# Last layernorm of a mixture-of-experts layer: from the sums of five experts, with late rows gathered and scattered

## What was changed

The plain adds stop after the fifth expert (`LATE = 5`). Then all sums so far are loaded, their statistics taken and the rows normalised and stored between the steps of experts 5 and 6 (counted from 0). For these two experts the sums of their own slots' tokens are gathered from HBM, their results added on VectorE, and the sums normalised tile by tile and scattered to the output over what the stores wrote. Expert 5's sums are also put back into `token_sums`, since expert 6 may hold the same tokens. Statistics and scales of the chunks are kept for all tiles, and the scales are taken in three groups of chunks. The core of the diff:

```diff
+LATE = EX - 2
...
-                sp.wait_ge(added, 16 * ST * EX)
+                sp.wait_ge(added, 16 * ST * LATE)
...
                 def down(e):
                     par = e % 2
                     for s in range(ST):
-                        if e >= 1:
+                        if e > LATE:
+                            pe.wait_ge(late_done, (e - 1 - LATE) * ST + s + 1)
+                        elif e >= 1:
                             pe.wait_ge(ye_done, (e - 1) * ST + s + 1)
...
+                def late_root(e, s):
+                    at = e - LATE
+                    act.wait_ge(late_mv_done, at * ST + s + 1)
+                    act.activation(late_sd[:, at, s:s + 1], late_mv[:, at, s, 1:2], ACT.Sqrt, bias=eps[:, 0:1])\
+                       .then_inc(late_sd_done, 1)
+
+                def late_normalise(e, s):
+                    at = e - LATE
+                    act.wait_ge(late_sh, at * ST + s + 1)
+                    act.activation(late_out[at][:, s, :], ye[e % 2][:, s, :], ACT.Identity, bias=late_shift[:, at, s:s + 1],
+                                   scale=late_rstd[:, at, s:s + 1]).then_inc(late_ready, 1)
...
                         elif e + 1 < EX:
                             normalise_rows(e + 1, j // 2)
+                        elif j == 0:
+                            root(1)
+                        else:
+                            if j == FT - 2:
+                                root(2)
+                            normalise(2 + j // 2)
...
+                        act.wait_ge(eps_done, 1)
+                        act.activation(warm[:, :], eps[:, :], ACT.Sqrt)
+                    if e >= LATE:
+                        if e == EX - 1:
+                            for n in range(GROUP_ENDS[2], NCH):
+                                normalise(n)
+                        for s in range(ST):
+                            late_root(e, s)
+                            late_normalise(e, s)
+                            if e == LATE and s == 0:
+                                root(0)
+                            if e == LATE and s < GROUP_ENDS[1]:
+                                normalise(s)
...
+                def late(e):
+                    at, y = e - LATE, ye[e % 2]
+                    if e == LATE:
+                        for n in range(2):
+                            statistics(n)
+                    dve.wait_ge(we_in[e % 2], 16 * ST * (e // 2 + 1))
+                    dve.wait_ge(before_in[at], 16 * ST)
+                    dve.wait_ge(added, 16 * ST * LATE)
+                    for s in range(ST):
+                        dve.wait_ge(dn_mm, e * ST + s + 1)
+                        dve.scalar_tensor_tensor(out=y[:, s, :], in0=ps[:, 4 + s, 0:D], scalar=we[e % 2][:, s, e:e + 1],
+                                                 in1=before_late[at][:, s, :], op0=ALU.mult, op1=ALU.add)\
+                           .then_inc(late_done, 1)
...
+                        if e == LATE:
+                            statistics(2 + s)
+                        if e == LATE and s == 0:
+                            scales(0)
...
                     for j in range(1, FT, 2):
                         dve.wait_ge(up_mm, e * FT + j + 1)
                         dve.tensor_scalar(hT[:, j, :], ps[:, 3, :], 0.0, None, ALU.max).then_inc(h_done[1], 1)
+                        if e == EX - 1 and j == 1:
+                            scales(1)
+                        elif e == EX - 1 and j < FT - 1:
+                            statistics(GROUP_ENDS[2] + j // 2 - 1)
+                        elif e == EX - 1:
+                            scales(2)
...
+                def gather_sums(e):
+                    pool.wait_ge(added, 16 * ST * LATE)
+                    if e > LATE:
+                        pool.wait_ge(late_sums_out, 16 * ST * (e - LATE))
+                    for s in range(ST):
+                        pool.indirect_dma_start(out=before_late[e - LATE][:, s, :], out_offset=None, in_=acc_rows,
...
+                def replace_sums(e):
+                    for n in range(NCH):
+                        pool.wait_ge(sums_in[n], sums_there)
+                    for s in range(ST):
+                        pool.wait_ge(late_done, (e - LATE) * ST + s + 1)
+                        pool.indirect_dma_start(out=acc_rows, out_offset=bass.IndirectOffsetOnAxis(
...
+                def store_late(e):
+                    pool.wait_ge(stored, 16 * NCH)
+                    if e > LATE:
+                        pool.wait_ge(late_stored, 16 * ST * (e - LATE))
+                    for s in range(ST):
+                        pool.wait_ge(late_ready, (e - LATE) * ST + s + 1)
+                        pool.indirect_dma_start(out=out_rows, out_offset=bass.IndirectOffsetOnAxis(
...
-                    add(e)
+                    if e < LATE:
+                        add(e)
+                    else:
+                        gather_sums(e)
+                        if e + 1 < EX:
+                            replace_sums(e)
                     if e + 2 < EX:
                         gather_weights(e + 2)
+                for e in range(LATE, EX):
+                    store_late(e)
+                pool.wait_ge(late_stored, 16 * ST * (EX - LATE))
```

More of the change, by code:

```diff
@@ L1489, in expert_phase @@
         ye = [sb(f"ye{p}", [P, ST, D], F32) for p in range(2)]
-        sums = sb("sums", [P, NT, D], F32)
[L1491 to L1495, removed]
+        before_late = [sb(f"sums_of_slots{p}", [P, ST, D], F32) for p in range(2)]
+        late_out = [sb(f"late_rows{p}", [P, ST, D], F32) for p in range(2)]
+        late_stats = sb("late_stats", [P, 2, ST, 6], F32)
+        late_mv = sb("late_mean_var", [P, 2, ST, 2], F32)
+        late_sd = sb("late_std", [P, 2, ST], F32)
+        late_rstd = sb("late_rstd", [P, 2, ST], F32)
+        late_shift = sb("late_shift", [P, 2, ST], F32)
+        sums = sb("sums", [P, NT, D], F32)
+        stats = sb("last_stats", [P, NT, 6], F32)
+        mv = sb("last_mean_var", [P, NT, 2], F32)
+        sd = sb("last_std", [P, NT], F32)
+        rstd = sb("last_rstd", [P, NT], F32)
+        shift = sb("last_shift", [P, NT], F32)
         eps = sb("last_eps", [P, 1], F32)
@@ L1515, in expert_phase @@
         added = sem("added")
-        sums_in = [sem(f"sums_in{n}") for n in range(NCH)]
+        sums_in, sums_there = t["x_in"], 32
         eps_done = sem("last_eps_done")
@@ L1524, in expert_phase @@
         stored = sem("stored")
+        before_in = [sem(f"sums_of_slots_in{e}") for e in range(LATE, EX)]
+        late_done = sem("late_sums_done")
+        late_sums_out = sem("late_sums_out")
+        late_step = sem("late_step")
+        late_mv_done = sem("late_mean_var_done")
+        late_sd_done = sem("late_std_done")
+        late_sh = sem("late_shift_done")
+        late_ready = sem("late_rows_done")
+        late_stored = sem("late_rows_stored")
         by_partition = acc_rows[0:T, :].rearrange("(p t) n -> p t n", p=P)
@@ L1530, in tiles_of, with tiles_of_group, group_of @@
             return slice(n * TPC, (n + 1) * TPC)
+        GROUP_ENDS = (0, 3, 6, NCH)
+        def tiles_of_group(g):
+            return slice(GROUP_ENDS[g] * TPC, GROUP_ENDS[g + 1] * TPC)
+        def group_of(n):
+            return sum(n >= end for end in GROUP_ENDS[1:])
         with nc.Block() as block:
@@ L1604, in evacuate, with root, normalise @@
                         act.activation(xeT[e % 2][:, k, :], ps[:, k, :], ACT.Copy).then_inc(xT_a, 1)
+                def root(g):
+                    mine = tiles_of_group(g)
+                    act.wait_ge(mv_done, GROUP_ENDS[g + 1] * TPC)
+                    act.activation(sd[:, mine], mv[:, mine, 1], ACT.Sqrt, bias=eps[:, 0:1]).then_inc(sd_done, 1)
+                def normalise(n):
+                    act.wait_ge(shift_done, group_of(n) + 1)
+                    for at in range(n * TPC, (n + 1) * TPC):
+                        act.activation(sums[:, at, :], sums[:, at, :], ACT.Identity, bias=shift[:, at:at + 1],
+                                       scale=rstd[:, at:at + 1]).then_inc(ln_done, 1)
+                def late_root(e, s):
[8 more added lines that the diff above has]
+                                   scale=late_rstd[:, at, s:s + 1]).then_inc(late_ready, 1)
                 def normalise_rows(e, s):
@@ L1701, in _, with statistics @@
                 dve.tensor_tensor(keep_shift[:, :], keep[:, :], z[:, :, D + 1], ALU.mult).then_inc(kept, 1)
-                def expert(e):
+                def statistics(n):
+                    dve.wait_ge(sums_in[n], sums_there)
+                    for at in range(n * TPC, (n + 1) * TPC):
+                        dve.bn_stats(stats[:, at, :], sums[:, at, :]).then_inc(st_done, 1)
+                    dve.wait_ge(st_done, (n + 1) * TPC)
+                    for at in range(n * TPC, (n + 1) * TPC):
+                        dve.bn_aggr(mv[:, at, :], stats[:, at, :]).then_inc(mv_done, 1)
@@ new lines, in scales @@
```

(47 more changed lines are left out.)

## What the kernel has to compute

```python
# B, S, H = 2, 2048, 256: 4096 tokens; 7 experts with weights, an eighth that passes x through; cap = 512
topk_vals, topk_idx = jax.lax.top_k(weights_flat, 2)
...
h = jax.nn.relu(jnp.einsum('ceh,ehi->cei', inputs, experts_inter))
out = jnp.einsum('cei,eih->ceh', h, experts_out) * in_w[..., None]
combined = jnp.zeros_like(x_flat).at[used_idx].add(out.reshape(-1, hidden))
combined = combined + x_flat * (noop_w * noop_mask)[:, None]
...
x = _layernorm(x + _L0_ffn_ref(x, ...), axis=-1)
```

## Baseline

| | before |
|---|---|
| median of three runs | 1161.91 us |
| the profiled execution's own time | 1162.99 us |
| its span | 1161.3 us |
| PE busy (share of the span) | 1050.6 us (90%) |
| ACT busy | 820.5 us (71%) |
| DVE busy | 435.6 us (38%) |
| POOL busy | 297.6 us (26%) |

### Its profile

One profiled execution on the slowest core, in us unless ns is written; L12 is line 12 of the kernel. 1 busy time (PEld: TensorE's weight loads), 2 busy tenths in 40 slices (PEclk: granted clock), 3 DMA queues, 4 the chain that ended last, 5 costly groups with the idle time before them and its releaser, 6 DMA issues. The chain is left out here.

```text
span 1161.3 us, 35241 instructions
## 1 busy us (share of the span) xinstructions
PE 1050.6 (90%) x15369; PEld 660.6 (57%) x15369; DVE 435.6 (38%) x998; ACT 820.5 (71%) x822; POOL 297.6 (26%) x442
## 2 busy tenths in 40 slices
PE   6888799999999999999899999999966599999980
PEld 3444375665675655675565675655554366666650
DVE  3667514532442322225433632422438411111115
ACT  3453499999999989999899999999925261111116
POOL 3222111222121121112221421111420426444320
PEclk9999899999999999999999999999988599999995
DMA  7454402222121111113222112110244255444317
GB/s 218 140 175 144 133 30 64 62 65 77 50 62 58 47 46 41 48 42 111 73 78 65 53 53 69 51 40 12 78 155 144 43 164 119 110 112 112 90 19 294
DMA packets 77214, 102.94 MB, mean 89 GB/s; under 512 B 14328, under 2 KB 63872, under 8 KB 77056
## 3 DMA queue, kind: packets, MB, share of 16 engines
q1 hardware_dynamic: 66224, 87.94, 24.3%
q0 software_dynamic: 6272, 7.49, 4.0%
q10 hardware_dynamic: 4560, 5.19, 1.4%
HBM read 65.44 MB, written 30.95 MB: 83 GB/s over the span
## 5 line engine op out<-in xcount | busy, mean ns | idle before, releaser
L906 ACT ACTIVATE prob<-ps 128x1536 f32<-128x1536 f32 (+4 forms) x504 | 667.2, 1466 | 38.3 <-PE ps L862 36.7
L862 PE MATMUL ps<-q_stack,k_stack 111*32 111x512 bf16 (+17 forms) x6848 | 431.3, 312 | 16.8 <-ACT prob L906 8.1
L886 PE MATMUL ps<-prob,v_head 128*32 128x128 f32 (+7 forms) x7228 | 431.1, 340 | 0.0
L862 PEld LDWEIGHTS ps<-q_stack,k_stack 111*32 111x32 bf16 (+5 forms) x6848 | 216.2, 97 | 204.5 <-ACT prob L906 113.3
L886 PEld LDWEIGHTS ps<-prob,v_head 128*32 128x32 f32 x7228 | 243.3, 110 | 78.7 <-issue 18.0
L917 POOL TENSOR_TENSOR prob<-prob,near_bias 128x128 f32<-128x128 f32 x256 | 125.6, 494 | 549.8 <-ACT prob L906 549.5
L917 DVE TENSOR_TENSOR prob<-prob,near_bias 128x128 f32<-128x128 f32 x256 | 86.0, 343 | 447.1 <-ACT prob L906 447.0
L935 DVE RECIPROCAL o_rec<-o_den 128x128 f32<-128x128 f32 x128 | 113.0, 922 | 0.6
L1627 ACT ACTIVATE hT<-ps 128x512 f32<-128x512 f32 x28 | 16.7, 597 | 132.5 <-PE ps L1574 122.2
L1574 PE MATMUL ps<-xeT,w 128*128 128x512 f32 x224 | 100.4, 607 | 0.7 <-issue 0.7
L1586 PE MATMUL ps<-w,hT 128*128 128x256 f32 x448 | 98.9, 382 | 0.0
(11 more groups left out here) (152 smaller groups left out, 563.6 us busy)
## 6 DMA issues: line engine op xcount, KB each, us to landing
qk_parts<-split SPq DMA_DIRECT2D x32, 384.0 KB, 2.9
w<-L_ffn_experts_inter_dram SPq DMA_DIRECT2D x7, 1024.0 KB
w<-n_L_ffn_experts_out_dram SPq DMA_DIRECT2D x7, 1024.0 KB
q_stack<-qk_parts SPq DMA_DIRECT2D x31, 192.0 KB
k_stack<-qk_parts SPq DMA_DIRECT2D x31, 192.0 KB
z_rows<-v SPq DMA_DIRECT2D x8, 516.0 KB, 3.3
xin<-in_L_attn_x_dram ACTq DMA_DIRECT2D x8, 512.0 KB, 3.7
heads<-o_out SPq DMA_DIRECT2D x128, 32.0 KB, 2.4
```

The lines of the kernel that those rows point to most:

```text
L862: mm = pe.matmul(ps[k:k + keys, SLOT_BANKS * (c % 2) + bank, col:col + z - a], k_st[n % STACKS][0:rows, kb * P + k:kb * P + k + keys], q_s ...
L886: mm = pe.matmul(ps[32 * g:32 * g + 32, 6 + n % 2, column:column + width * times], vh[n % 2][:, kb, :], moving, start=g not in begun, stop ...
L906: act.activation(prob[:, c % RING, 0:at + z - a], ps[:, bank:bank + SLOT_BANKS, :].rearrange("p c n -> p (c n)")[:, 0:at + z - a], ACT.Exp ...
```

## Forecast, written ahead of the run

GpSimd's scatter chain, not ScalarE, was to set the end: last matmul about 1129.3 us, four scatters to about 1133, four more and landing about 1142, plus some 0.6 us gives about 1143; stated 1143.5 us, range 1138.5 to 1150.

## Measured

Change in run time: -1.0%.

| | before | after |
|---|---|---|
| median | 1162.03 us (4 runs) | 1150.09 us (4 runs) |
| ratio to before, 95% interval | | 0.9896 [0.9881, 0.9912] |
| the profiled execution's own time | 1162.99 us | 1150.59 us |
| its span | 1161.3 us | 1148.9 us |
| DVE busy / ACT busy / POOL busy | 435.6 / 820.5 / 297.6 us | 441.9 / 826.2 / 305.0 us |

The account below looks back on a forecast made before the run.

Parts of the forecast that it names:

- The exposed tail moves under the matmuls: The 32.5 us after the last matmul, mostly last-layernorm work on ScalarE and VectorE, would move under experts 5 and 6.
- A late tile asks about 3.3 us of VectorE and 3 us of ScalarE and just keeps step with TensorE: Expert 5's slot tiles: four tiles against 13.83 us of matmuls, first about a microsecond late, last matmul at about 1129.3 us.
- GpSimd's two rows of four scatters set the end: Output scatters of experts 5 and 6: first four end at about 1133 us, four more and their landing at about 1142 us.
- The span ends with that landing: Kernel's end: the span was to close when expert 6's last scatter lands, about 1142 us, with nothing added behind it.
- The other side: ScalarE: eleven roots among ReLU and Identity, two table loads of 1.28 us each, 28 us; about 1164 us; slower 0.03.

## Review

### Why the prediction was right in direction, and its gain too large

In this part a late tile is one of the four tiles of 128 slots of expert 5 or 6, a chunk is a set of four tiles of the 4096 sums, and the gather fetches from HBM the sums so far of expert 5's tokens.

The main cause of the outcome is a trade. From the last matmul to the end the changed kernel needs 14.95 us instead of 32.5 us, because loads, statistics, normalisations and stores of all tokens now run under experts 5 and 6: 17.5 us gained. The chunks' share of that work, put between the late tiles of expert 5, made VectorE and ScalarE late for the ReLU of expert 6, and TensorE lost 6.4 us there. That leaves 11.2 us; the other 1.2 us between the two profiles lie ahead of that stretch, whose start moves by more than that from run to run (1084.32, 1087.28 and 1090.96 us in the profiles of the kernel before and of two runs that edit only its end). With the chunk work between the late tiles left out, the first layer of expert 6 took 13.73 us again instead of 20.10, and the median was 1142.68 us; that run leaves out work that the result needs.

The prediction said 1143.5 us with a range to 1150; measured were 1150.09 us (1149.41 to 1151.05), at the edge. Point by point:

- *The exposed tail moves under the matmuls.* Right: 32.5 to 14.95 us. ScalarE's 16.4 us and VectorE's 11.2 us, which the prediction named as most of the 32.5 us, ran beside each other, within 20.8 us (1137.46 to 1158.24 us).
- *A late tile asks about 3.3 us of VectorE and 3 us of ScalarE and just keeps step with TensorE, which loses about 0.5 us.* This step failed; TensorE lost 6.4 us, 5.9 us more than forecast. The two engines were added up one by one, but a late tile passes from VectorE to ScalarE and back, and one can find the other at a chunk: for the second tile's root VectorE waited 1.25 us, since ScalarE was normalising a chunk. The tiles took 4.34, 4.41 and 3.50 us, against 3.46 us of matmuls. A pace that at best keeps step cannot make up a late start, and the start was 2.8 us late, where one was expected, since the gather shared the DMA with the loads of all sums. With six of the eight loads held back until the gather had landed, the layer took 16.17 us and the median was 1145.9 us: the late gather is some 3.9 us of the 6.4, but none of it is lost once the chunk work is gone.
- *The clock was not thought of.* Of the 6.4 us, 4.41 us are idleness; most of the rest is the granted clock, 0.63 on average over the 4.63 us behind it: the 24 matmuls behind the wait took 12.26 us, and 10.57 us where a wait of 2.17 us left the clock at 1.00. What the clock costs does not follow the length of the wait. In two other runs of the changed kernel with an edit at its very end, TensorE waited 4.10 and 3.60 us, the clock was at 0.50 for the whole 4.63 us behind that, and the 24 matmuls took 13.15 and 13.41 us. So the layer took 20.68 and 20.44 us, longer than behind the wait of 4.41 us. The Trainium skill ("TensorE: Matmul & The Clock Gate", section "What's actually happening") says that the array drops to 1.2 GHz when it has been idle; the fall behind the three longer waits agrees with it.
- *GpSimd's two rows of four scatters set the end, some 12.7 us from the last matmul to the last landing.* The right chain, sized too long: 8.7 us (1133.95 to about 1142.7 us). The scatters follow each other at 1.3 us and land in 2.4 us, where up to 1.86 and 3 us were assumed; a row of four with its landing took 6.3 us, where about 9 us were counted.
- *The span ends with that landing.* Wrong by 6.2 us, as large a miss as the one at TensorE; the prediction put nothing there. GpSimd's program closes late: the kernel before, with nothing added but a wait that held GpSimd until the last store, became 7.0 us longer from expert 5's second layer to the end. SyncE waits for the same store in the kernel before, and there the span ended 3.1 us after the last normalisation, of which a store's landing takes 2.6 us. With the changed kernel's last wait on SyncE's queue instead, GpSimd's program ended earlier and 7.0 us instead of 8.6 us passed behind its last scatter's start. This also limits what the serial scatters are worth: without expert 5's four the last scatter started 3.0 us earlier, and the end came only 1.2 us earlier.
- *The other side: table loads around the roots.* None happened in the last 80 us; the one load for the root, 1.28 us, had run at 953.8 us, behind the first expert. The Trainium skill ("ScalarE: Activation LUTs", section "Table sets: the hidden batching unit") says that cheap functions such as ReLU, copy and identity stand in every table set; the trace agrees, with the roots among them and not one load.

The terms add up: last matmul 4.65 us later in the span than forecast (5.9 us more lost, less the earlier start of 1.2 us), 4.0 us less to the last landing, 6.2 us of close, together 6.9 us over the forecast span of 1142 us, which is the 1148.9 us measured. That the number still came out at the edge of the range is in part luck: scatters that were counted 4.0 us too long hid most of one of the two misses. To its span the prediction added 0.6 us, which makes 1142.6 us and not quite the 1143.5 us it named; the profiled execution's time is 1.7 us above its span, the median 1.2 us. The 1164 us of the other side were not worked out from the 28 us of table loads.

Open stays what GpSimd does in the 6 to 8 us of its close, which no record shows, and why the end came later behind a scatter before which GpSimd had idled (8.0 and 7.4 us after its landing, 6.2 us in the change).

### What to carry to other kernels

Take these as advice from one kernel. Filling the idle time of helper engines is safe only with slack: where a piece of work passes from one engine to another and back, add up the round trip with whatever else each engine has queued, and compare that with the producer's pace. Keeping step is not enough when the start can be late. Order the small gather that the next step waits for ahead of the bulk loads that share its DMA. And look which engine's program ends last: work moved to GpSimd at the end of this kernel brought a closing time that had not shown before.

### What the runs showed of the hardware

- A GpSimd program that is held to the end closes late: 7.0 us for one wait without any DMA, and nothing recorded for 7.4 us behind the landing of one scatter, and for 6.2 us in the change. In the kernel before no such stretch shows; GpSimd's last add had landed at 1133.94 us of 1161.3, so a close of that length would have been over before the end.
- TensorE's granted clock fell behind idle stretches of 4.41, 4.10 and 3.60 us (0.63, 0.50 and 0.50 over the next 4.63 us) and did not behind one of 2.17 us (1.00). The longest of them cost the least: 24 matmuls took 12.26, 13.15 and 13.41 us behind the three, 10.57 us at the full clock.
- GpSimd's issue of an indirect DMA took 1.56 us with addition, 1.0 us without, for the same 128 rows of 256 elements.
